# Window attention on eight cores: heads laid out in partition quadrants, probabilities turned in 32x32 blocks by VectorE, one softmax per slot

**Trace summary.** How to read it: one execution, slowest core, us unless ns; L and a number is a source line. 1 busy time by engine, 2 the same in 40 slices (tenths; PEclk the granted TensorE clock), 3 DMA queues, 4 the chain that set the end, 5 groups by cost and what they waited for, 6 DMA issues and landing times.

```text
span 536.6 us, 31828 instructions; the slowest of 8 cores (530.3 to 536.6 us)
## 1 busy us (share of the span) xinstructions
PE 461.0 (86%) x14074; PEld 348.8 (65%) x14074; DVE 396.7 (74%) x777; ACT 414.9 (77%) x859; POOL 384.8 (72%) x402
## 2 busy tenths in 40 slices
PE   0008889899999999999999899899899999999885
PEld 0004557677777777777677677676677767777764
DVE  3874797967977877787797697597687777796761
ACT  0108789888899898898799699698698878888653
POOL 0003298878879878879878779678678878877882
PEclk9999999999999999999999999899899999999989
DMA  8992553453354345345427237246244435235510
GB/s 228 336 326 65 144 136 82 119 163 92 112 161 127 110 127 149 98 119 167 120 78 192 65 108 191 65 108 172 66 126 133 126 104 150 68 103 151 134 36 17
DMA packets 44169, 69.42 MB, mean 129 GB/s; under 512 B 6016, under 2 KB 39808, under 8 KB 44032
## 3 DMA queue, kind: packets, MB, share of 16 engines
q1 hardware_dynamic: 42336, 66.08, 43.6%
q10 hardware_dynamic: 1696, 1.31, 0.9%
HBM read 24.90 MB, written 4.72 MB: 55 GB/s over the span
## 4 chain that ended last, share of the span: by engine, by line
PE 79%; issue 5%; DMA 5%; POOL 5%; DVE 2%; ACT 2%; POOLq 0%; SPq 0%; ACTq 0%; DVEq 0%
PE ring L769 18%; PE ring L837 14%; PE ring L818 13%; PE ring L804 13%; PE ring L854 12%; PE ring L758 9%; DMA k_sb<-x_ch 5%; POOL e_in L354 2%; POOL probs L373 2%; DVE stats L596 1%; ACT q_sb L477 1%; POOL e_half L364 1%; ACT e_sb L521 0%; POOL xv L382 0%; DVE w_qkv L592 0%
## 5 line engine op out<-in xcount | busy, mean ns | idle before, releaser
L354 POOL TENSOR_TENSOR e_in<-s_pos,row_max 128x512 f32<-128x512 f32 x144 | 148.2, 1044 | 41.1 <-DVE row_max L668 37.9
L373 POOL TENSOR_TENSOR probs<-e_sb,row_inv 128x512 f32<-128x512 f32 x144 | 147.4, 1044 | 0.8 <-DVE row_inv L686 0.8
L769 PE MATMUL ring<-xqk,w_qkv 64*64 64x384 f16 x2304 | 120.8, 329 | 9.6 <-issue 8.6
L544 ACT ACTIVATE o_sb<-ring 128x512 f32<-128x512 f32 x144 | 79.1, 609 | 36.5 <-PE ring L837 35.8
L659 DVE TENSOR_TENSOR s_pos<-ring,pos_up 128x512 f32<-128x512 f32 x144 | 92.5, 683 | 15.6 <-PE ring L804 14.6
L501 ACT ACTIVATE v_tok<-ring 128x512 f32<-128x512 f32 x144 | 79.0, 611 | 27.7 <-PE ring L758 21.4
L521 ACT ACTIVATE e_sb<-e_in 128x512 f32<-128x512 f32 x144 | 92.4, 666 | 7.7 <-POOL e_in L354 7.7
L837 PEld LDWEIGHTS ring<-pt_sb,v_sb 64*64 64x64 f32 x4608 | 76.5, 135 | 30.9 <-issue 29.5
L837 PE MATMUL ring<-pt_sb,v_sb 64*64 64x64 f32 x4608 | 86.4, 221 | 9.9 <-issue 8.2
L644 DVE COPY k_sb<-ring 128x384 f32<-128x384 f32 x144 | 71.3, 550 | 30.1 <-PE ring L769 29.9
L668 DVE TENSOR_REDUCE row_max<-s_pos 128x8 f32<-128x512 f32 x144 | 93.2, 675 | 0.0
(11 more groups left out here) (41 smaller groups left out, 323.4 us busy)
## 6 DMA issues: line engine op xcount, KB each, us to landing
v_sb<-v_tok SPq DMA_DIRECT2D x192, 192.0 KB, 3.4
k_sb<-x_ch SPq DMA_DIRECT2D x18, 512.0 KB, 8.4
xv_in<-x_steps SPq DMA_DIRECT2D x24, 192.0 KB, 3.1
xqk_in<-x_pairs SPq DMA_DIRECT2D x12, 384.0 KB, 4.8
res<-x_out SPq DMA_DIRECT2D x24, 192.0 KB, 3.6
out<-y_sb SPq DMA_DIRECT2D x24, 192.0 KB, 3.7
k_sb<-wkv ACTq DMA_DIRECT2D x2, 256.0 KB, 9.6
k_sb<-wq ACTq DMA_DIRECT2D x2, 128.0 KB, 7.4
```

Source lines behind the costliest of these rows:

```text
L354: pool.tensor_tensor(e_in[:, w], s_pos[:, w], row_max[:, w, :, None].broadcast_to([P, HEADS, L]), ALU.subtract).then_inc(sub_made, 1)
L373: pool.tensor_tensor(probs[:, par, :, w, :], e_sb[:, par, w], row_inv[:, par, w, :, None].broadcast_to([P, HEADS, L]), ALU.mult).then_inc( ...
L769: last = mm(banks_of(use)[st][w * DH:(w + 1) * DH, 0:PAIR_TOK], w_qkv[r, w_part, col:col + DH], xqk[r, pair % 2, x_part, w * PAIR_TOK:(w + ...
```

**Starting point.**

| | us | share of the span |
|---|---|---|
| median of the runs (539.38 to 562.01) | 550.69 | |
| the profiled execution's own time | 538.41 | |
| its span, slowest core | 536.6 | |
| PE busy | 461.0 | 86% |
| PEld (weight load) busy | 348.8 | 65% |
| ACT (ScalarE) busy | 414.9 | 77% |
| DVE (VectorE) busy | 396.7 | 74% |
| POOL (GpSimd) busy | 384.8 | 72% |
| PE in the chain of waits that ended last | | 79% |

**Task.**

```python
x = x + attention(group_norm(x, 32 groups))
def attention(x):                      # rolled by (-4, -4), cut into windows of L = 64 tokens
    q, k, v = x @ Wq * DH ** -0.5, *split(x @ Wkv)
    sim  = einsum('bhid,bhjd->bhij', q, k) + pos_emb
    out  = einsum('bhij,bhjd->bhid', softmax(sim), v)
    return out.reshape(nw, L, HEADS * DH) @ Wo + bo     # rolled back
```

**Change tried.**

- A head pair lives in a quadrant of 32 partitions: scores of a slot have 32 queries of a head in the quadrant (tiles of 64x32, 64 matmuls a slot in place of 32). The product with v has K = 32 and accumulates two parts (tiles of 32x64, also 64 matmuls a slot in place of 32), into two pairs of banks.
- The transposes and the copies of their result are gone. VectorE turns the 32x32 blocks of the probabilities of a slot in one instruction from SBUF to SBUF.
- Softmax instructions cover a slot (1024 elements a partition) in place of a window (512). POOL adds halves of the rows of both windows, and VectorE's sums read only those.
- ScalarE copies all of q, k and v, with one instruction for two banks.
- Each third of a step has the same pattern on every engine. The residual is loaded into the output's buffer (three of them), and constants of the start share memory with q.

```diff
-HALF = HEADS // 2
+QUADS = 4
+EVEN = HEADS // QUADS
+ROWS = L // 2
+ROW_SL = SLICES // 2
+ROW_TOK = UNIT_TOK // 2
+HELD = SETS * EVEN * 2
+RES = 3
...
-AHEAD = (("v", 0), ("v", 1), ("q", 0), ("k", 0), ("v", 2), ("q", 1), ("k", 1), ("k", 2), ("q", 2), ("q", 3), ("k", 3))
+AHEAD = (("v", 0), ("q", 0), ("k", 0), ("v", 1), ("q", 1), ("k", 1), ("v", 2), ("q", 2), ("k", 2), ("q", 3), ("k", 3))
...
+        pt_sb = sb("pt_sb", [P, WIN, SETS, EVEN, 2, 2, ROWS])
+        o_sb = sb("o_sb", [P, SLICES, TILES, QUADS, WIN, EVEN, UNIT_TOK])
+        y_sb = sb("y_sb", [P, RES, SETS, SET_TOK])
+        ring = [pb(f"ring{i}", [P, 2, 512]) for i in range(PAIRS)]
...
-            def below_max(slot, w):
-                if not is_slot(slot):
-                    return
-                wait(pool, max_made, of_pair(slot, w))
-                wait(pool, exp_made, of_pair(slot - 1, w))
-                pool.tensor_tensor(e_in[:, w], s_pos[:, w], row_max[:, w, :, None].broadcast_to([P, HEADS, L]),
+            def below_max(slot):
+                if not is_slot(slot):
+                    return
+                wait(pool, max_made, slot + 1)
+                wait(pool, exp_made, slot)
+                pool.tensor_tensor(e_in[:, :, :], s_pos[:, :, :], row_max[:, :, None].broadcast_to([P, WIN * HELD, L]),
                                    ALU.subtract).then_inc(sub_made, 1)
-            def half_sums(slot, w):
-                if not is_slot(slot):
-                    return
-                wait(pool, exp_made, of_pair(slot, w))
-                wait(pool, sum_made, of_pair(slot - 1, w))
-                e = e_sb[:, slot % 2, w]
+            def half_sums(slot):
+                if not is_slot(slot):
+                    return
+                wait(pool, exp_made, slot + 1)
+                wait(pool, sum_made, slot)
+                e = e_sb[:, slot % 2]
                 pool.tensor_tensor(e_half[:, :, :], e[:, :, 0:L // 2], e[:, :, L // 2:L], ALU.add).then_inc(half_made, 1)
-            def probabilities(slot, w):
+            def probabilities(slot):
                 if not is_slot(slot):
                     return
                 par = slot % 2
                 wait(pool, inv_made, slot + 1)
-                if slot >= 2:
-                    wait_filled(pool, ("t", slot - 2))
-                pool.tensor_tensor(probs[:, par, :, w, :], e_sb[:, par, w], row_inv[:, par, w, :, None].broadcast_to(
-                    [P, HEADS, L]), ALU.mult).then_inc(norm_made, 1)
...
-                half_sums(slot - 1, 1)
-                below_max(slot, 0)
-                below_max(slot, 1)
-                probabilities(slot - 1, 0)
-                probabilities(slot - 1, 1)
-                half_sums(slot, 1)
-                below_max(slot + 1, 0)
-                below_max(slot + 1, 1)
-                probabilities(slot, 0)
-                probabilities(slot, 1)
+                probabilities(slot - 2)
+                half_sums(slot - 1)
+                below_max(slot)
+                probabilities(slot - 1)
+                half_sums(slot)
+                below_max(slot + 1)
                 low_for_v(step + 2)
-                half_sums(slot + 1, 1)
-                below_max(slot + 2, 0)
-                below_max(slot + 2, 1)
-                probabilities(slot + 1, 0)
-                probabilities(slot + 1, 1)
+                probabilities(slot)
+                half_sums(slot + 1)
+                below_max(slot + 2)
...
                 wait_filled(act, use)
-                for st in range(SETS):
-                    nc.scalar.activation(head_rows(k_sb, pair, st, s), tokens_of(banks_of(use)[st]),
-                                         ACT.Copy).then_inc(free_of(use), 1)
+                nc.scalar.activation(head_rows(k_sb, pair, s), tokens_of(banks_of(use)), ACT.Copy).then_inc(free_of(use), 1)
...
+            def exps(slot):
+                if not is_slot(slot):
+                    return
+                wait(act, sub_made, slot + 1)
+                wait(act, norm_made, slot - 1)
+                nc.scalar.activation(e_sb[:, slot % 2], e_in[:, :, :], ACT.Exp, scale=1.0 / SIM_UP).then_inc(exp_made, 1)
...
             def read_o(slot):
                 if not is_slot(slot):
                     return
                 step, tile = divmod(slot, TILES)
-                use = ("o", slot)
-                wait_filled(act, use)
-                if tile == 0 and step >= 1:
-                    wait_filled(act, ("out", step - 1))
-                for w in range(WIN):
-                    nc.scalar.activation(o_sb[:, :, w, tile].rearrange("p s h t -> p h s t"),
-                                         banks_of(use)[w][:, :].rearrange("p (h s t) -> p h s t", h=HEADS, s=SLICES),
-                                         ACT.Copy).then_inc(free_of(use), 1)
+                for two in range(2):
+                    use = ("o", slot, two)
+                    wait_filled(act, use)
+                    if tile == 0 and step >= 1:
+                        wait_filled(act, ("out", step - 1))
+                    nc.scalar.activation(
+                        o_sb[:, :, tile, two * QUADS // 2:(two + 1) * QUADS // 2].rearrange(
+                            "p s g w e t -> p g s (w e t)"),
+                        banks_of(use)[:, :, 0:WIN * EVEN * L].rearrange("p g (s n) -> p g s n", s=SLICES),
+                        ACT.Copy).then_inc(free_of(use), 1)
...
             for step in range(STEPS + 1):
                 slot = TILES * step
-                exps(slot - 1, 0)
-                read_pt(slot - 3, 0)
-                read_pt(slot - 3, 1)
-                read_v(part(step, 0))
-                exps(slot - 1, 1)
-                read_v(part(step, 1))
+                read_part(part(step, 0))
+                exps(slot - 1)
+                read_part(part(step, 1))
+                read_part(part(step, 2))
                 read_o(slot - 3)
-                read_q(part(step, 2))
-                read_pt(slot - 2, 0)
-                read_pt(slot - 2, 1)
-                exps(slot, 0)
-                exps(slot, 1)
+                read_part(part(step, 3))
+                exps(slot)
+                read_part(part(step, 4))
+                read_part(part(step, 5))
                 high_for_v(step + 2)
-                read_v(part(step, 4))
                 read_o(slot - 2)
-                read_q(part(step, 5))
-                read_pt(slot - 1, 0)
-                read_pt(slot - 1, 1)
+                read_part(part(step, 6))
+                exps(slot + 1)
+                read_part(part(step, 7))
+                read_part(part(step, 8))
+                read_o(slot - 1)
+                read_part(part(step, 9))
+                read_part(part(step, 10))
                 if step % 2 == 1:
                     high_for_qk(step // 2 + 2)
-                exps(slot + 1, 0)
-                read_o(slot - 1)
-                exps(slot + 1, 1)
-                read_q(part(step, 8))
-                read_q(part(step, 9))
-                read_k(part(step, 10))
...
-                for st in range(SETS):
-                    nc.vector.tensor_copy(head_rows(k_sb, pair, st, s),
-                                          tokens_of(banks_of(use)[st])).then_inc(free_of(use), 1)
...
+            def maxima(slot):
+                if not is_slot(slot):
+                    return
+                wait_read(dve, ("s", slot))
+                nc.vector.reduce_max(row_max[:, :], s_pos[:, :, :], AX.X).then_inc(max_made, 1)
+            def sums(slot):
+                if not is_slot(slot):
+                    return
+                wait(dve, inv_made, slot)
+                wait(dve, half_made, slot + 1)
+                nc.vector.reduce_sum(row_sum[:, :], e_half[:, :, :], AX.X).then_inc(sum_made, 1)
             def inverses(slot):
                 if not is_slot(slot):
                     return
-                wait(dve, sum_made, of_pair(slot, 1))
-                nc.vector.reciprocal(row_inv[:, slot % 2], row_sum[:, :, :]).then_inc(inv_made, 1)
+                wait(dve, sum_made, slot + 1)
+                nc.vector.reciprocal(row_inv[:, slot % 2], row_sum[:, :]).then_inc(inv_made, 1)
+            def turn_probabilities(slot):
+                if not is_slot(slot):
+                    return
+                wait(dve, norm_made, slot + 1)
+                if slot >= 1:
+                    wait_filled(dve, ("o", slot - 1, 1))
+                nc.vector.transpose(pt_sb[:, :, :, :, :, :, :].rearrange("p w c e a b n -> p (w c e a b n)"),
+                                    probs[:, slot % 2].rearrange("p x n -> p (x n)")).then_inc(pt_made, 1)
...
+                turn_probabilities(slot - 3)
+                add_positions(slot)
+                maxima(slot)
+                sums(slot - 1)
+                inverses(slot - 1)
                 normalise_for_v(step + 2)
+                turn_probabilities(slot - 2)
```

(169 more changed lines are left out.)

188 lines of the change are left out of this document (74 added, 114 removed).

**Estimate beforehand.** The prediction took POOL to be the new bound: 75 us outside the steady part, 432 us of POOL and some 5 us for ScalarE's first reads sum to 512 us, range 492 to 580.

**After the run.** The kernel now needs 45.2% more time.

The changed kernel takes 783.82 us (780.58 to 794.51), the one before 540.82 us beside it (medians of 11 and 10 executions): ratio 1.4521, 95% interval 1.446 to 1.4582. It is slower by 243 us, outside the range that was forecast. In some executions the cores of a die run at a lower granted clock and take longer; the ratios with an interval leave these out, and beside the last two experiments all seven executions of the kernel before were of that kind (granted clock 0.89 to 0.98), so those two have no ratio.

A forecast was written before the change was run, and what follows sets the result against it.

The forecast's parts named there:

- TensorE needs 380 us: TensorE's busy time: 461 us less 81 us of transposes, with scores and product with v keeping 84 and 86 us.
- Eight tiles in flight: Scores and product with v: a 64-column matmul costs about 9 ns with eight smaller tiles, after about 18 with four.
- The strongest way to the other side: Scores and product: tiles overlap no better or issue is limited, 170 us more, about 600 us or 570; slower by over 2%: 0.30.
- 18 ns a pair: Scores and product with v: the pace seen before, 84.4/4608 us a matmul, taken as a possible limit on issuing instructions.
- POOL becomes the bound with 432 us: POOL: subtraction 148.2, product 147.4, half sums about 100 after 52.6, and 37 us of remainders make it the new bound.
- against 390: Busy time of VectorE and of ScalarE after the change, each forecast at about 390 us.
- the estimate was 1.25: VectorE's 72 turns of 1024 elements: an estimated 1.25 us each, 90 us in all.
- 512 us in all: Whole kernel: forecast time, against about 539 us for an undisturbed run of before; faster by over 2% given 0.56.
- 75 us outside the steady part: Time in which TensorE is not busy before, 461.0 of 536.6 us, mostly in the first slices ahead of the first score.
- 5 us: Start of the kernel: some 5 us more because ScalarE alone now reads the first q, k and v.

The follow-up runs named there:

- the last two experiments: Changed kernel with only the product with v's matmuls halved, 128 columns wide: 653.52 us; kernel before with both stages' matmuls halved, 128 wide: 546.89 us.

**Why the prediction was wrong.**

The main cause: TensorE runs out of instructions. Splitting each matmul of the scores and of the product with v in two, less the transposes, raises its matmuls from 14,074 to 22,714, each with a weight load. In the trace TensorE's instructions come in packets of 16 KiB, 256 instructions, at best 3.3 us and on average 4.0 us apart. 178 packets at 4.0 us are 712 us, and the first comes some 53 us after the start, which makes some 765 us; it took 784. In 127 pauses with 194 us in sum TensorE stood still and resumed 1.1 to 1.7 us after a packet had landed. Halving the matmuls of the two stages in the changed kernel, with the same tiles and as many streamed columns, brought it from 783.8 to 557.3 us. Splitting each of them in two in the kernel before, with its order, layout and softmax untouched, brought that one from 537.8 to 815.2 us. Halving the columns in the changed kernel at the same number of instructions left 792.6 us.

Point by point:

- **TensorE loses 81 us of transposes, scores and product with v keep their 84 and 86 us with twice the matmuls, and TensorE needs 380 us (forecast): this step failed.** It priced matmuls by the array alone and put the supply of their instructions at nothing. The two stages ran with 274 us of busy time and 159 us of idle time ahead of them, 137 us of it waits for nothing that the profile shows, and TensorE was busy for 542.7 us.
- **Eight tiles in flight make a matmul of 64 columns cost 9 ns in place of 18 (forecast).** The size was off as well. Leaving out gaps of over 200 ns, starts within a stage are 11.0 (scores) and 12.3 ns (product) apart, after 14.8 and 15.0 ns before. Twice the number at these distances is 215 us against 137, so 78 us more even with instructions at hand. That takes back nearly all that the transposes gave. The Trainium skill, page "TensorEngine Tiling (Array Packing)", section "Available Configurations", lists eight tiles for 64x32 and 32x64 where 64x64 has four; at 64 columns the trace shows a pace 1.2 to 1.35 times as high, not twice. With 128 columns eight tiles come close to twice: at a granted clock of 1.00 (core 0) starts were 14.3 and 15.1 ns apart in the changed kernel with wide matmuls, and 26.2 ns in the kernel before with wide ones. With 32 columns they were still 8.9 and 10.2 ns apart, after 10.3 and 11.2 with 64. So at 64 columns two small matmuls took 20.6 to 22.4 ns where one in a 64x64 tile took 14.6 to 14.9, and at 128 columns 28.6 to 30.2 where one took 26.2.
- **The strongest way to the other side: instructions can't be issued faster than 18 ns a pair, 570 to 600 us.** It looked in the right place but with the wrong mechanism and far too low a price. Pairs of a weight load and a matmul start 11 to 12 ns apart for up to 128 pairs, and then TensorE stands until the next packet is there: 3.6 us for 128 pairs, by the time that each packet taken away gave back, or 4.0 us, the mean distance, are 28 to 31 ns a pair over a dense stretch. The 18 ns were the busy time of a 64-column matmul in the kernel before and followed the columns: with half as many matmuls of 128 columns in the same 64x64 tiles the two stages were busy for 84.7 and 86.0 us (at a mean clock of 0.90), after 84.4 and 86.4 us (at 0.99).
- **POOL becomes the bound with 432 us (forecast).** That failed with the step above. Its load was near (407.8 us) and so were VectorE's (409.1 against 390) and ScalarE's (386.8 against 390); VectorE's turn of a slot's probabilities took 1.24 us, the estimate was 1.25. None of them bounds a kernel of 784 us.
- **512 us in all: 75 us outside the steady part, 432 us of POOL and 5 us (forecast).** Relieving most of the supply did not reach it either: with half the matmuls in both stages the kernel took 557.3 us, 3.5% over before (1.0353, interval 1.0245 to 1.046), in a span of 553.5 us. Of that POOL was busy for 406.4, and the time outside the steady part came near its size: POOL had 78 idle us ahead of its first subtraction and behind its last product. What the sum left out are 70 us of idle POOL in between, so POOL was no full bound there either. Two waits of TensorE in that run are known, by their size and not by what they cost. TensorE still waited for packets for 37.8 us. And for 45.5 us the product with v waited for VectorE's addition to the scores. By the code, a third of a step uses the banks in the order scores, two projections, and two pairs for the product, so the second of the product is the fifth in a ring of four and takes the scores' own pair. No run removed either wait alone, so what each costs by itself stays open. (In the kernel before, the slices ahead of TensorE's first matmul are three, 40 us, and not four with 54 us; the rest of the 75 us lies elsewhere.)

The kernel before had a warning in its profile: 111 packets for its 28,148 TensorE instructions, 4.28 us apart in the steady part, where the median is 4.0 and the shortest 3.3, and 19 waits for a packet with 24.2 us. TensorE had next to no room for more instructions per microsecond, whatever they computed. Why the packets of a starved TensorE come 4.0 us apart on average and not 3.3 us, no run shows.

**What to carry to other kernels.**

Count TensorE's instructions per microsecond as a resource of its own: two per matmul in this profile, and two such pairs for each f32 product here (64 calls a slot and 72 slots gave 9216 matmuls), in packets of 256 that come about 4 us apart when TensorE is short of them. A split into smaller tiles that keeps the time in the array but doubles the matmuls pays only if there is room for the packets. If the instruction queue's packets already stand about 4 us apart (4.28 in the kernel before), spend changes on fewer and wider matmuls. In a trace the sign is idle time ended by "issue" in the middle of a dense group, at equal counts of instructions, which ends a fixed time (1.4 us here) after a packet of that queue has landed.

**What the runs showed of the hardware.**

- Instruction packets for TensorE (16 KiB) took 1.1 us each, never followed each other in under 3.2 us on any core of any run, and in the changed kernel TensorE resumed a median of 1.4 us after one landed. With the kernel's own DMA bytes more than halved the steady distance went only from 4.00 to 3.92 us.
- The mean granted clock was 0.99 to 1.00 before, 0.86 to 0.91 in the changed kernel, whose TensorE often stood still, and 0.77 to 0.80 with the shorter streams, each a mixture of stretches at 1.00 and 0.50 (2.4 and 1.2 GHz), with 9% or less at 0.81. From the changed kernel to the one with shorter streams the clock fell by a tenth and the time rose by 1%, with as many packets.
- At a clock of 1.00, f32 matmuls in bursts started 14.6 to 14.9 ns apart with 64x64 tiles and 64 columns and 26.2 ns with 128; with eight smaller tiles (64x32 and 32x64) it was 8.9 to 10.2 ns with 32 columns, 10.3 to 11.2 with 64 and 14.3 to 15.1 with 128.
- VectorE's turn of 128x1024 f32 in 32x32 blocks took 1.24 us, about what a reduction or an addition of as many elements takes (1.22 us).
- One POOL subtraction of 1024 elements took 1904 ns where two of 512 took 2 x 1044, so merging saved 9%; the product took 1935 ns, 7% less.
